# Two-layer image kernel on eight cores: attention products of TensorE as 64x32 tiles, with even and odd heads half a slot apart

## The chip, the cores and the metric

One Trainium2 chip, eight cores; each computes one image of the batch, with no traffic between them. The metric is device time in microseconds of the slowest core, as the median of several executions.

## The reference, cut to what matters

```python
x = _L0_conv_ref(x, ...)   # spectral branches along h and w: rfft, threshold, irfft, linear; then mixed and reweighted
B, H, W, d_model = x.shape          # 8, 56, 56, 128
x_seq = x.reshape(B, H * W, d_model)
scores = jnp.einsum('bhqd,bhkd->bhqk', q, k) / jnp.sqrt(jnp.float32(d_k))   # 8 heads, d_k = 16, 3136 tokens
scores = scores + _spatial_bias_matrix(spatial_bias, H, W)[None, None]      # by |dh| + |dw|
attn = jax.nn.softmax(scores, axis=-1)
ctx = jnp.einsum('bhqk,bhkd->bhqd', attn, v)
out = ctx @ wo + bo                  # then the residual and a layer norm
```

## The kernel before, in words

`front` computes the two spectral branches (L199 forward products, L212 inverse, L226 the linear map, L240 transposes) and, beside it, the bias tables. Thirteen strips of a table by position difference are loaded in five groups by SP (L432). For each strip ScalarE rounds it to f16 (L313, `max_bias`), VectorE writes the rest `bias` = strip - rounded (L404), and POOL copies the rounded part into two 32-row blocks of `bias` (L185). A product with a 64-row identity so adds both parts. SP loads the next strips when those before are split; ScalarE's queue loads the second linear weight matrix (L329) after the eighth product of the first branch.

`layer1` starts with small tables (L1177), mixing on VectorE (L1160 to L1170) and projections (L909 to L916). Then attention runs over 14 chunks n (2 groups of 4 heads x 7 blocks of 448 queries), each in 49 slots; slot s = 49n + i. All scores are held transposed, keys on partitions and 448 queries along the bank. In a slot:

- `maxima` (L832), for chunk n + 1 and more, 54 slots ahead: two units, each four 64x32 products (64 rows contracted, 32 columns out) into one of three banks. VectorE adds the bias and takes the maximum over keys (L1051, with a read of its accumulator). When a chunk's 98 units are there it joins them (L1063, L1066), and at i = 46 a side product (L921) turns them into rows, which ScalarE copies in four casts (L1005) into spare rows of the queries `qs`.
- `biases` (L847): two units, even and odd, of 4 + 4 64x32 products into two banks. Each waits in `emptied` until the unit four places before has left its bank of a ring of four.
- `query_key` (L863): 2 x 4 128x32 products, added to the same banks. The keys `ks` hold the head's 64 rows and, in the other 64, a column that picks the negative maximum from the queries' spare rows, so that one product adds scores and maximum. ScalarE takes exp of each unit's bank (L1015, `weights`) into one of 14 buffers.
- `weigh` (L898), in every second slot and in the first two of a chunk for the chunk before (25 of 49 slots): four 128x32 f32 products (eight records, since an f32 product is recorded twice) of values and weights, added up in one bank over 25 key tiles. After the last tile ScalarE copies the bank (L1023, `copy_context`, i = 2), and the next chunk's first weighing (i = 3) waits for that copy.

The order on TensorE is written out: maxima, biases, scores, then weighing; in slots with weighing biases come before the maxima in the program. A `side` product (Q, K, V, rows, output mix) takes a bank of the same ring. Other engines run through the same slots with semaphores. The first 54 slots (s < 0) have maxima only, beside the last projections; the last 54 have none.

## Time and profile before

| | |
|---|---|
| median of 3 runs (lowest, highest) | 1300.64 us (1300.21, 1301.88) |
| the profiled execution, its own time | 1300.64 us |
| its span, slowest core (all: 1286.1 to 1298.8) | 1298.8 us |
| TensorE products busy | 1215.4 us, 94%, 20074 records |
| VectorE busy | 945.7 us, 73% |
| ScalarE busy | 775.1 us, 60% |
| POOL busy | 120.8 us, 9% |
| L832 / L847 / L863 / L898 busy | 292.8 / 260.1 / 386.8 / 324.2 us |

Times are of the slowest core. Busy time of products is that in which at least one was in flight: up to eight tiles run together, each 0.36 us or longer, so a full engine and one that changes over between groups look alike. The start of one group to the start of the next tells more.

### The profile page before, as it was taken

The page shows a single profiled execution, that of the slowest core. Times are in us where ns is not written, and L with a number is a line of the kernel's source. Part 1 is how long each engine was busy: PE and PEld are TensorE (multiplying, and loading weights), DVE is VectorE, ACT ScalarE, POOL GpSimd, SP SyncE. Part 2 cuts the span into 40 slices and gives each one's busy share as a digit, 9 for nine tenths or more (in the row PEclk, how much of TensorE's full clock was granted, in tenths as well). Part 3 has the DMA queues.
Part 4 walks back from the last instruction along what each step waited for, and adds up shares of the span by engine and source line. Part 5 has one row for each costly group of instructions (what it writes and reads, how often), then busy time and mean ns, then how long its engine had stood idle before and what let it go on. Part 6 is the DMA issues. An engine that isn't in the chain of part 4 may idle for free.

```text
span 1298.8 us, 49076 instructions; the slowest of 8 cores (1286.1 to 1298.8 us)
## 1 busy us (share of the span) xinstructions
PE 1215.4 (94%) x20074; PEld 410.5 (32%) x20074; DVE 945.7 (73%) x3133; ACT 775.1 (60%) x1591; POOL 120.8 (9%) x117
## 2 busy tenths in 40 slices
PE   6799777999999999999999999999999999999995
PEld 3344431322223232323232322223232332323232
DVE  2443577788888888888888888888888888888213
ACT  1122125427677777777777777776767667676772
POOL 0222136400000000000000000000101010020210
PEclk9899865559999999999999999999999999999997
DMA  7826114500000000000000000000000000000000
GB/s 173 156 69 94 49 56 129 135 2 3 3 18 3 14 7 11 10 11 10 10 10 10 11 3 18 3 18 3 18 10 17 10 3 25 3 18 3 17 10 8
DMA packets 33686, 38.38 MB, mean 30 GB/s; under 512 B 8353, under 2 KB 30518, under 8 KB 33334
## 3 DMA queue, kind: packets, MB, share of 16 engines
q1 hardware_dynamic: 32710, 33.50, 10.9%
q8 instruction: 160, 2.62, 0.8%
q10 hardware_dynamic: 752, 1.74, 0.8%
q14 instruction: 64, 0.52, 0.1%
HBM read 26.63 MB, written 8.58 MB: 27 GB/s over the span
## 4 chain that ended last, share of the span: by engine, by line
PE 73%; issue 6%; DVE 5%; ACT 3%; POOL 0%; ACTq 0%; DVEq 0%
PE l_ps L863 24%; PE l_ps L898 19%; PE l_ps L832 13%; PE l_ps L847 12%; ACT qs L1005 2%; PE l_ps L911 1%; DVE neg_max L1063 1%; DVE summed L1051 1%; PE l_ps L914 1%; PE l_ps L926 1%; ACT branch_rows L1015 1%; PE l_ps L930 1%; DVE partial L1051 1%; PE l_ps L927 1%; ACT ctx_raw L1023 0%
## 5 line engine op out<-in xcount | busy, mean ns | idle before, releaser
L1051 DVE CUSTOM_DVE_ANT_0 summed<-l_ps,max_bias 128x448 f16<-128x448 f32 x1372 | 798.3, 622 | 155.3 <-PE l_ps L832 153.1
L1015 ACT ACTIVATE branch_rows<-l_ps 128x448 f32<-128x448 f32 x1372 | 669.0, 542 | 290.1 <-PE l_ps L863 284.9
L863 PE MATMUL l_ps<-qs,ks 128*32 128x448 f16 x5488 | 386.8, 359 | 0.0
L898 PE MATMUL l_ps<-branch_rows,v 128*32 128x448 f32 x2800 | 324.2, 539 | 4.6 <-ACT ctx_raw L1023 4.4
L832 PE MATMUL l_ps<-ks,qs 64*32 64x448 f16 x5488 | 292.8, 371 | 12.5 <-DVE partial L1051 12.1
L847 PE MATMUL l_ps<-bias,id 64*32 64x448 f16 x5488 | 260.1, 356 | 6.7 <-ACT qs L1005 3.6
L832 PEld LDWEIGHTS l_ps<-ks,qs 64*32 64x32 f16 x5488 | 101.4, 90 | 289.5 <-DVE partial L1051 273.8
L863 PEld LDWEIGHTS l_ps<-qs,ks 128*32 128x32 f16 x5488 | 82.9, 94 | 216.9 <-issue 216.9
L847 PEld LDWEIGHTS l_ps<-bias,id 64*32 64x32 f16 x5488 | 77.9, 89 | 159.2 <-issue 121.2
L1051 DVE DVE_READ_ACCUMULATOR2_ANT partial<- 128x1 f32 x1372 | 113.8, 83 | 0.0
L898 PEld LDWEIGHTS l_ps<-branch_rows,v 128*32 128x32 f32 x2800 | 83.0, 110 | 61.9 <-ACT ctx_raw L1023 10.1
L199 PE MATMUL front_ps<-samples,dft 112*112 112x448 f32 x128 | 53.3, 581 | 14.9 <-ACT odd L283 8.1
L226 PE MATMUL front_ps<-mlp_t,dft 112*120 112x448 f32 x128 | 53.1, 575 | 8.3 <-issue 6.2
L754 POOL TENSOR_TENSOR ctx<-ctx_raw,recip 128x448 f32<-128x448 f32 x7 | 8.0, 1140 | 550.0 <-DMA recip<-inverse_scratch 550.0
L185 POOL COPY bias<-max_bias 32x832 f16<-32x832 f16 x26 | 27.1, 1042 | 139.8 <-DVE bias L404 138.7
L766 POOL TENSOR_SCALAR res<-res,moments,newton 128x128 f32<-128x128 f32 x24 | 18.7, 793 | 227.5 <-DVE newton L1147 227.5
L1114 DVE COPY res<-l_ps 128x512 f32<-128x512 f32 x7 | 4.8, 691 | 47.8 <-PE l_ps L930 47.8
L199 PEld LDWEIGHTS front_ps<-samples,dft 112*112 112x112 f32 x128 | 24.3, 192 | 43.4 <-issue 27.5
L306 ACT COPY samples<-front_ps 56x448 f32<-56x448 f32 x16 | 8.4, 525 | 46.0 <-PE front_ps L226 46.0
L226 PEld LDWEIGHTS front_ps<-mlp_t,dft 112*120 112x120 f32 x128 | 24.6, 196 | 34.9 <-issue 32.0
L1005 ACT CAST qs<-l_ps 4x448 f16<-4x448 f32 x56 | 26.5, 519 | 14.4 <-PE l_ps L921 13.9
L404 DVE TENSOR_TENSOR bias<-near,max_bias 128x832 f16<-128x832 f32 x13 | 14.7, 1153 | 26.2 <-ACT max_bias L313 26.2
(106 smaller groups left out, 488.6 us busy)
## 6 DMA issues: line engine op xcount, KB each, us to landing
stacks_scratch<-ctx SPq DMA_DIRECT2D x28, 224.0 KB, 2.5
near<-planes_scratch SPq DMA_DIRECT2D x64, 78.0 KB
qs<-stacks_scratch SPq DMA_DIRECT2D x28, 112.0 KB, 2.7
recip<-inverse_scratch SPq DMA_DIRECT2D x52, 56.0 KB, 2.0
samples<-in_z_h SPq DMA_DIRECT2D x2, 784.0 KB, 9.7
samples<-in_z_w SPq DMA_DIRECT2D x2, 784.0 KB, 16.6
mlp_t<-in_mlp_h_t SPq DMA_DIRECT2D x1, 1568.0 KB, 25.7
x_t_sb<-in_x_t SPq DMA_DIRECT2D x1, 1568.0 KB, 26.5
```

The lines of the kernel that those rows point to most:

```text
L185: nc.gpsimd.tensor_copy(w["bias"][rows, r], w["max_bias"][rows, r]).then_inc(high_copied, 1)
L199: last = nc.tensor.matmul(ps[0:KT, 2 * (1 - odd_half) + im, 0:HALF], dft[:, odd_half, k, c0:c0 + KT], samples[:, r, odd_half, k, :], start ...
L226: last = nc.tensor.matmul(ps[0:GP + W, IB + n % 2, 0:HALF], rec[:, k, pair * 2 * GP:pair * 2 * GP + GP + W], mlp_t[:, k, hf * HALF:(hf + 1 ...
L404: nc.vector.tensor_tensor(block_rows(w["bias"][:, r]), near_rows(r), block_rows(w["max_bias"][:, r]), ALU.subtract).then_inc(strip_split, 1)
L766: last = nc.gpsimd.tensor_scalar(res[:, u, :], res[:, u, :], moments[:, u, 0:1], newton[:, 0, u:u + 1], ALU.subtract, ALU.mult)
L832: last = nc.tensor.matmul(ps[32 * quarter:32 * quarter + 32, bank, 0:CH], qs[n % XB][part, head, first:first + 32], ks[g][part, head, keys ...
L847: nc.tensor.matmul(ps[32 * quarter:32 * quarter + 32, bank_of(unit), 0:CH], id64[part, keys], w["bias"][part, n % NB - bh + NB - 1, NB - 1 ...
L863: last = nc.tensor.matmul(ps[32 * quarter:32 * quarter + 32, bank_of(unit), 0:CH], ks[g][:, heads[h], first:first + 32], qs[n % XB][:, hea ...
L898: last = nc.tensor.matmul(ps[32 * j:32 * j + 32, CB, 0:CH], v[:, v0:v0 + 32], p[unit % PB][:], start=t == 0, stop=t == KTILES - 1, skip_gr ...
L1005: last = nc.scalar.copy(qs[m % XB][beside, j, :], ps[beside, bank, 0:CH])
L1015: nc.scalar.activation(p[unit % PB][:], ps[:, bank_of(unit), 0:CH], ACT.Exp).then_inc(exp_done, 1)
L1051: nc.vector.tensor_tensor_reduce(summed[unit % 2][:], ps[:, AB + unit % MAXIMA, 0:CH], bias.rearrange("p s t -> p (s t)"), 1.0, LOWEST, AL ...
```

## The change

All products of the attention slots have 64 contracted rows. The even and odd heads lie in the two halves of the partitions, so `ks` and `qs` have no spare rows, and the negative maximum is added by a product of its own, `less_maximum`, from `neg_rows` (one copy of all rows, in place of four casts). A slot now issues four groups of eight products, in which a product of one half stands beside one of the other: bias of the even unit with `less_maximum` of the odd unit of the slot before; scores of the even unit with maxima; then weighing, where there is one; `less_maximum` of the even unit with bias of the odd unit; maxima with scores of the odd unit. ScalarE's exponentials follow in that order. The ring of score banks has three, the maxima three, and the context two: weighing takes each half of the keys into its own bank, eight products where there were four, and VectorE adds the second bank to ScalarE's copy (`add_context`), for which the next chunk's weighing and the sums' store wait. The bias tables exist twice, for both halves; VectorE writes them in two instructions for each strip, and POOL sends each group's other half across by two DMAs. The small planes share the second branch's buffer. Long casts and fills for the spare rows go, and V is copied without exchange of quarters (both not shown below).

```diff
@@ -85,7 +85,8 @@
         low = [t[0:KT] for t in low_and_mean]
         y = [sb(f"y{r}", [KT, NK, HALF]) for r in range(2)]
         near = sb("near", [128, STRIPS, STRIP + 8])
-        quarter, mirror, half_plane, plane = sb("quarter", [H, W]), sb("mirror", [W, DIAG]), sb("half_plane", [W, DIAG]), sb("plane", [DIAG, DIAG])
+        quarter, mirror = y[1][0:H, 0, 0:W], y[1][0:W, 1, 0:DIAG]
+        half_plane, plane = y[1][0:W, 2, 0:DIAG], y[1][0:DIAG, 3, 0:DIAG]
         partial = [t[:, 0:W * NB].rearrange("c (w m) -> c w m", m=NB) for t in low_and_mean]
...
@@ -179,11 +180,17 @@
             pool.wait_ge(wo_clear, 1)
-            for r in range(NR):
-                pool.wait_ge(strip_split, r + 1)
-                for rows in (slice(0, 32), slice(BT, BT + 32)):
-                    nc.gpsimd.tensor_copy(w["bias"][rows, r], w["max_bias"][rows, r]).then_inc(high_copied, 1)
-            pool.wait_ge(high_copied, 2 * NR)
+            for strips in GROUPS_OF_STRIPS:
+                for r in strips:
+                    pool.wait_ge(strip_split, 2 * (r + 1))
+                    for within in range(2):
+                        rows = slice(within * BT, within * BT + 32)
+                        nc.gpsimd.tensor_copy(w["bias"][rows, within, r], w["max_bias"][rows, r]).then_inc(high_copied, 1)
+                pool.wait_ge(high_copied, 2 * (strips[-1] + 1))
+                group = slice(strips[0], strips[-1] + 1)
+                for within in range(2):
+                    made, other = slice(within * BT, within * BT + BT), slice((1 - within) * BT, (2 - within) * BT)
+                    pool.dma_start(w["bias"][other, within, group], w["bias"][made, within, group]).then_inc(w["bias_crossed"], 16)
         @block.tensor
...
@@ -364,6 +371,8 @@
                 nc.vector.tensor_tensor(high[0][:], high[0][:], odd[0][:], ALU.mult)
                 link(nc.vector.tensor_tensor(high[1][:], high[1][:], odd[0][:], ALU.mult))
                 after()
+                if n == 2:
+                    dve.wait_ge(planes_kept, BW * 16)
                 for im in range(2):
                     nc.vector.tensor_tensor(y[r][:, im * 2 + jt, :], low[im], high[im][:], ALU.add).then_inc(y_ready, 1)
...
@@ -401,8 +410,10 @@
                 for r in strips:
                     dve.wait_ge(strip_rounded, r + 1)
-                    nc.vector.tensor_tensor(block_rows(w["bias"][:, r]), near_rows(r), block_rows(w["max_bias"][:, r]),
-                                            ALU.subtract).then_inc(strip_split, 1)
+                    for within in range(2):
+                        rows = slice(within * BT + 32, within * BT + BT)
+                        nc.vector.tensor_tensor(block_rows(w["bias"][rows, within, r]), near_rows(r)[rows], block_rows(w["max_bias"][rows, r]),
+                                                ALU.subtract).then_inc(strip_split, 1)
             dve.wait_ge(thr_in, 48)
...
@@ -455,8 +466,10 @@
         XB = 3
         KTILES = 25
-        ks = [sb(f"ks{g}", [128, HG, TOK], F16) for g in range(NG)]
-        qs = [sb(f"qs{i}", [128, HG, CH], F16) for i in range(XB)]
+        ks = [sb(f"ks{g}", [128, HG // 2, TOK], F16) for g in range(NG)]
+        qs = [sb(f"qs{i}", [128, HG // 2, CH], F16) for i in range(XB)]
+        neg_rows = [sb(f"neg_rows{i}", [128, CH], F16) for i in range(2)]
+        pick = sb("pick", [128, HG, 32], F16)
         VSIZE = KTILES * HEADS * VW + 32 - VW
         v = sb("v", [128, VSIZE])
...
@@ -488,8 +501,8 @@
         LAST = N - 1
         ps = ctx.enter_context(nc.psum_tensor("l1_ps", [128, 8, 512], F32))
-        EB, AB, CB = 0, 4, 7
-        RING, MAXIMA = 4, 3
+        EB, AB, CB = 0, 3, 6
+        RING, MAXIMA = 3, 3
...
@@ -806,16 +809,16 @@
...
-            def max_unit(mu):
+            def side_by_side(*products):
+                for quarter in range(4):
+                    for product, unit in products:
+                        product(unit, quarter, ps[32 * quarter:32 * quarter + 32])
+            def max_waits(mu):
...
@@ -826,67 +829,90 @@
                     pe.wait_ge(keys_in[g][kc], 32)
                 if mu >= MAXIMA:
                     pe.wait_ge(max_done, mu - MAXIMA + 1)
-                part, bank, keys = slice(e * BT, e * BT + BT), AB + mu % MAXIMA, slice(kc * CH, (kc + 1) * CH)
-                for quarter in range(4):
-                    head, first = quarter % 2 * 2 + e, bw * BT + quarter // 2 * 32
...
-                for unit in (2 * ep, 2 * ep + 1):
-                    query_key(unit)
+            def maxima(mu, quarter, rows):
+                n, i = divmod(mu // 2, NP)
+                part, pair, first = half_of(mu), quarter % 2, i % NB * BT + quarter // 2 * 32
+                last = nc.tensor.matmul(rows[:, AB + mu % MAXIMA, 0:CH], qs[n % XB][part, pair, first:first + 32],
+                                        ks[n // NB % NG][part, pair, i // NB * CH:(i // NB + 1) * CH], start=True, stop=True)
+                if quarter == 3:
+                    last.then_inc(score_ready, 1)
+            def bias(unit, quarter, rows):
+                n, (t, j) = unit // 98, tile_and_head(unit)
+                bh, bw = key_blocks(t)[quarter // 2]
+                nc.tensor.matmul(rows[:, bank_of(unit), 0:CH], id64[half_of(j), j % 2 * 32:j % 2 * 32 + 32],
+                                 w["bias"][half_of(j), quarter % 2, n % NB - bh + NB - 1, NB - 1 - bw:2 * NB - 1 - bw, :],
+                                 start=True, stop=True)
+            def query_key(unit, quarter, rows):
+                n, (t, j) = unit // 98, tile_and_head(unit)
+                pair = j // 2 if t < 24 else quarter // 2
+                first = token0(*key_blocks(t)[quarter // 2]) + quarter % 2 * 32
+                nc.tensor.matmul(rows[:, bank_of(unit), 0:CH], ks[n // NB % NG][half_of(j), pair, first:first + 32],
+                                 qs[n % XB][half_of(j), pair, :], start=False, stop=True, skip_group_check=True)
+            def less_maximum(unit, quarter, rows):
+                n, (t, j) = unit // 98, tile_and_head(unit)
+                head = j if t < 24 else quarter // 2 * 2 + j
+                last = nc.tensor.matmul(rows[:, bank_of(unit), 0:CH], pick[half_of(j), head, :], neg_rows[n % 2][half_of(j), :],
+                                        start=False, stop=True, skip_group_check=True)
+                if quarter == 3:
+                    last.then_inc(exp_ready, 1)
+            def slot(s):
+                even, odd = 2 * s, 2 * s + 1
+                to_come = 2 * (s + AHEAD)
+                if s < 0:
+                    products = [(maxima, mu) for mu in (to_come - 1, to_come) if mu >= 0]
+                    for _, mu in products:
+                        max_waits(mu)
+                    side_by_side(*products)
+                    return
+                if s == 0:
+                    pe.wait_ge(w["bias_crossed"], 2 * len(range(0, NR, 3)) * 16)
+                products = []
+                if s < N * NP:
+                    emptied(pe, even)
+                    products.append((bias, even))
+                if s:
+                    products.append((less_maximum, odd - 2))
+                side_by_side(*products)
+                products = []
+                if s < N * NP:
+                    products.append((query_key, even))
+                if to_come - 1 < 2 * N * NP:
+                    max_waits(to_come - 1)
+                    products.append((maxima, to_come - 1))
+                side_by_side(*products)
+                for where in weighed_at(s):
+                    weigh(*where)
+                if s < N * NP:
+                    emptied(pe, odd)
+                    if s % NP == 0:
+                        pe.wait_ge(rows_copied, s // NP + 1)
+                    side_by_side((less_maximum, even), (bias, odd))
+                    products = [(query_key, odd)]
+                    if to_come < 2 * N * NP:
+                        max_waits(to_come)
+                        products.insert(0, (maxima, to_come))
+                    side_by_side(*products)
             def weigh(n, t):
                 g = n // NB % NG
                 if t == 0:
                     if n:
-                        pe.wait_ge(ctx_copied, n)
+                        pe.wait_ge(ctx_added, n)
                     else:
                         pe.wait_ge(folded_in, 17)
...
@@ -894,9 +920,11 @@
                 pe.wait_ge(exp_done, last_unit(n, t) + 1)
                 for j in range(HG):
                     unit = n * 98 + unit_at[t, j if t < 24 else j % 2]
-                    v0 = (t * HEADS + head_place(g * HG + j)) * VW
-                    last = nc.tensor.matmul(ps[32 * j:32 * j + 32, CB, 0:CH], v[:, v0:v0 + 32], p[unit % PB][:],
-                                            start=t == 0, stop=t == KTILES - 1, skip_group_check=True)
+                    v0 = (t * HEADS + g * HG + j) * VW
+                    for half in range(2):
+                        keys = half_of(half)
+                        last = nc.tensor.matmul(ps[32 * j:32 * j + 32, CB + half, 0:CH], v[keys, v0:v0 + 32], p[unit % PB][keys, :],
+                                                start=t == 0, stop=t == KTILES - 1, skip_group_check=True)
                 last.then_inc(pv_done, 1)
...
@@ -937,15 +965,14 @@
                 side(*what)
             for s in slots:
                 n, i = divmod(s, NP)
-                if s < 0:
-                    maxima(s + AHEAD)
-                elif n < N:
-                    scores(s, s + AHEAD)
-                for where in weighed_at(s):
-                    weigh(*where)
+                if s <= N * NP:
+                    slot(s)
+                else:
+                    for where in weighed_at(s):
+                        weigh(*where)
                 if s == N * NP + I_SPREAD:
-                    pe.wait_ge(ctx_copied, N)
+                    pe.wait_ge(ctx_added, N)
                     nc.tensor.matmul(ps[:, CB, 0:CH], spread[:], ctx_raw[LAST % 2][:], start=True, stop=True).then_inc(sums_spread, 1)
                 for what in sides_at(s):
...
                     last.then_inc(v_copied, 1)
                 elif what == SIDE_ROWS:
                     act.wait_ge(side_ready, number + 1)
-                    if m == 0:
-                        act.wait_ge(beside_set[2], 2 * XB)
-                    if m >= XB:
...
-                            last = nc.scalar.copy(qs[m % XB][beside, j, :], ps[beside, bank, 0:CH])
-                    last.then_inc(rows_copied, 1)
+                    if m >= 2:
+                        act.wait_ge(exp_ready, (m - 1) * NP * 2)
+                    nc.scalar.copy(neg_rows[m % 2][:], ps[:, bank, 0:CH]).then_inc(rows_copied, 1)
...
@@ -1024,13 +1038,11 @@
             for what in first_sides:
                 side(*what)
-            for j in range(HG):
-                pick_maxima(nc.scalar.copy, 0, j)
             for s in slots:
                 n, i = divmod(s, NP)
-                if 0 <= s < N * NP:
-                    weights(2 * s)
-                    weights(2 * s + 1)
+                for unit in (2 * s - 1, 2 * s):
+                    if 0 <= unit < 2 * N * NP:
+                        weights(unit)
                 if n >= 1 and i == 2:
                     copy_context(n - 1)
                 for what in sides_at(s):
@@ -1064,6 +1076,11 @@
                                             AX.X, ALU.max, negate=True).then_inc(neg_ready, 1)
                 dve.wait_ge(neg_ready, n * 5 + 4)
                 nc.vector.tensor_copy(neg_max[:, :, BT:BT + HG], neg_max[:, :, 0:HG]).then_inc(neg_ready, 1)
+            def add_context(k):
+                dve.wait_ge(ctx_copied, k + 1)
+                nc.vector.tensor_tensor(ctx_raw[k % 2][:], ps[:, CB + 1, 0:CH], ctx_raw[k % 2][:], ALU.add).then_inc(ctx_added, 1)
...
@@ -1175,6 +1192,9 @@
             for j in range(HG):
                 head, sum_row = slice(32 * j, 32 * j + 32), 32 * j + DK
                 nc.vector.tensor_copy(spread[:, head], w["ident"][:, sum_row:sum_row + 1].broadcast_to([128, 32]))
+            for j in range(HG):
+                one = j % 2 * BT + j
...
@@ -1187,11 +1207,13 @@
                 n, i = divmod(s, NP)
                 mp = s + AHEAD
-                if mp < N * NP:
-                    maximum(2 * mp)
-                    maximum(2 * mp + 1)
-                    if (mp + 1) % NP == 0:
-                        join(mp // NP)
+                for unit in (2 * mp - 1, 2 * mp):
+                    if 0 <= unit < 2 * N * NP:
+                        maximum(unit)
+                        if unit % 98 == 97:
+                            join(unit // 98)
+                if n >= 1 and i == 2:
+                    add_context(n - 1)
                 if n >= 1 and i == 13:
```

## Rows read from the trace of the kernel before

**Rows 1.** One stretch: its us, busy PE, PEld, DVE, ACT, POOL; clock, DMA, GB/s

```profile
700.00:800.00 100.00, 97.48 (x1958) 29.45 (x1962) 83.46 (x288) 71.56 (x148) 1.14 (x1) 1.00 0.04 10
```

**Rows 2.** Timeline of one pair of slots: start, length, what ran, idle before

```profile
523.85 0.38 PE L832 MATMUL l_ps<-ks,qs 64*32 64x448 f16 x8
...
524.05 0.37 PE L847 MATMUL l_ps<-bias,id 64*32 64x448 f16 x8
...
524.35 0.56 PE L863 MATMUL l_ps<-qs,ks 128*32 128x448 f16 x8
524.78 1.98 ACT L1015 ACTIVATE branch_rows<-l_ps 128x448 f32<-128x448 f32 x4 [0.77 <-PE l_ps L863]
...
524.85 0.38 PE L847 MATMUL l_ps<-bias,id 64*32 64x448 f16 x8
...
525.35 0.56 PE L863 MATMUL l_ps<-qs,ks 128*32 128x448 f16 x8
...
525.74 0.92 PE L898 MATMUL l_ps<-branch_rows,v 128*32 128x448 f32 x8
...
526.59 0.38 PE L832 MATMUL l_ps<-ks,qs 64*32 64x448 f16 x8
```

**Rows 3.** The exponentials of line 1015: durations in ns, least, median, most

```profile
L1015 ACT ACTIVATE branch_rows<-l_ps x1372: 516/543/579, 292.0 to 1276.4; 128x448 f32<-128x448 f32 x196
```

**Rows 4.** Timeline at a chunk's maxima rows, and the same place a chunk later

```profile
636.69 0.98 ACT L1015 ACTIVATE branch_rows<-l_ps 128x448 f32<-128x448 f32 x2 [0.76 <-PE l_ps L863]
...
636.76 0.38 PE L921 MATMUL l_ps<-id,neg_max 128*128 128x64 f16 x7
...
637.38 0.38 PE L847 MATMUL l_ps<-bias,id 64*32 64x448 f16 x8 [0.24 <-ACT branch_rows L1015]
...
637.69 1.91 ACT L1005 CAST qs<-l_ps 4x448 f16<-4x448 f32 x4
...
639.74 0.38 PE L847 MATMUL l_ps<-bias,id 64*32 64x448 f16 x8 [0.24 <-ACT qs L1005]
...
706.73 0.35 PE L921 MATMUL l_ps<-id,neg_max 128*128 128x64 f16 x6
```

**Rows 5.** Timeline where the context is copied

```profile
645.88 0.54 ACT L1023 COPY ctx_raw<-l_ps 128x448 f32<-128x448 f32 x1
...
646.47 0.58 PE L898 MATMUL l_ps<-branch_rows,v 128*32 128x448 f32 x4 [0.33 <-ACT ctx_raw L1023]
```

**Rows 6.** Timeline after a join of the maxima

```profile
634.08 0.08 DVE L1051 DVE_READ_ACCUMULATOR2_ANT partial<- 128x1 f32 x1
...
634.22 0.37 PE L832 MATMUL l_ps<-ks,qs 64*32 64x448 f16 x4 [0.46 <-DVE partial L1051]
```

**Rows 7.** TensorE's timeline in the ramp, where only maxima are made

```profile
210.16 0.56 PE L832 MATMUL l_ps<-ks,qs 64*32 64x448 f16 x4 [0.37 <-DVE partial L1051]
...
272.68 12.00 PE L832 MATMUL l_ps<-ks,qs 64*32 64x448 f16 x88 [0.37 <-DVE partial L1051]
```

**Rows 8.** VectorE's timeline at the start of layer 1

```profile
175.48 1.46 DVE L1177 COPY spread<-ident_sb 128x32 f32<-128x32 f32 x4
...
179.09 0.62 DVE L1164 TENSOR_TENSOR recip<-l_ps,recip 128x448 f32<-128x448 f32 x1 [0.76 <-PE l_ps L909]
```

**Rows 9.** TensorE's timeline in the slots without maxima, one pair

```profile
1234.43 0.38 PE L847 MATMUL l_ps<-bias,id 64*32 64x448 f16 x8
...
1236.79 0.38 PE L847 MATMUL l_ps<-bias,id 64*32 64x448 f16 x8
```

**Rows 10.** The front: timelines of VectorE, of ScalarE and of TensorE

```profile
86.76 3.58 DVE L404 TENSOR_TENSOR bias<-near,max_bias 128x832 f16<-128x832 f32 x3 [7.63 <-ACT max_bias L313]
...
108.94 0.89 ACT L313 CAST max_bias<-near 128x832 f16<-128x832 f32 x1 [7.14 <-DMA near<-planes_scratch]
...
111.68 4.85 PE L226 MATMUL front_ps<-mlp_t,dft 112*120 112x448 f32 x8 [2.10 <-DVE samples L377]
...
137.91 17.41 PE L226 MATMUL front_ps<-mlp_t,dft 112*120 112x448 f32 x40 [5.56 <-issue]
```

More of the change, by code:

```diff
@@ L532, in key_blocks @@
             return [(NB - 1, NB - 1)] * 2
-        def pick_maxima(copy, g, j):
-            beside, one = slice((1 - j % 2) * BT, (2 - j % 2) * BT), (1 - j % 2) * BT + j
-            copy(ks[g][beside, j, :], w["ident"][beside, one:one + 1].broadcast_to([BT, TOK])).then_inc(beside_set[g], 1)
         token0 = lambda bh, bw: (bh * NB + bw) * BT
@@ L793, in _ @@
             pool.wait_ge(tables_set, 4)
-            for e in range(2):
-                beside = slice((1 - e) * BT, (2 - e) * BT)
-                for q in qs:
-                    nc.gpsimd.memset(q[beside, e::2, :], 0.0).then_inc(beside_set[2], 1)
-                pool.wait_ge(beside_set[2], (e + 1) * XB)
             for s in slots:
@@ L828, in max_unit @@
                     pe.wait_ge(max_done, mu - MAXIMA + 1)
-                part, bank, keys = slice(e * BT, e * BT + BT), AB + mu % MAXIMA, slice(kc * CH, (kc + 1) * CH)
-                for quarter in range(4):
-                    head, first = quarter % 2 * 2 + e, bw * BT + quarter // 2 * 32
-                    last = nc.tensor.matmul(ps[32 * quarter:32 * quarter + 32, bank, 0:CH], qs[n % XB][part, head, first:first + 32],
-                                            ks[g][part, head, keys], start=True, stop=True)
@@ L834, in max_unit @@
-                last.then_inc(score_ready, 1)
-            def biases(ep):
-                n = ep // NP
-                for unit in (2 * ep, 2 * ep + 1):
-                    emptied(pe, unit)
-                for quarter in range(4):
-                    for unit in (2 * ep, 2 * ep + 1):
-                        t, j = tile_and_head(unit)
-                        bh, bw = key_blocks(t)[quarter // 2]
-                        keys = within_block(quarter, j)
-                        part = slice(2 * keys.start, 2 * keys.start + BT)
-                        nc.tensor.matmul(ps[32 * quarter:32 * quarter + 32, bank_of(unit), 0:CH], id64[part, keys],
-                                         w["bias"][part, n % NB - bh + NB - 1, NB - 1 - bw:2 * NB - 1 - bw, :], start=True, stop=True)
```

82 lines of the change are left out of this document (22 added, 60 removed).

## The prediction

> **What bounds the kernel now.** I read first the busy shares over a stretch of the attention part, then the TensorE timeline of one pair of slots, then the places where TensorE stands still, then the projection part and the front. In the stretch [rows 1] TensorE is busy 97% at a granted clock of 1.00 (the 2.4 GHz level), VectorE 83%, ScalarE 72%. "Busy" hides what costs here: the timeline [rows 2]. A slot without weighing takes 1.00 us (bias 0.20, maxima 0.20 with 0.10 more before the next group, scores 0.50), a slot with weighing 1.74 (0.20 + 0.30 + 0.39 + 0.85), a pair 2.74 (523.85 to 526.59). Eight 64x32 products fill the array in one pass of 0.20. Eight 128x32 products take two waves. From 64x32 to 128x32 the next group starts 0.30 after the last, not 0.20; back to 64x32 it takes 0.50 and 0.85 where 0.39 and 0.75 would be the array's work. So four changes of tile shape cost about 0.10 each, 0.41 a pair. From scores to weighing, both 128x32, nothing is lost (0.39). ScalarE needs 0.54 for an exponential [rows 3], and waits for TensorE before each group of four (0.77, the same rows). So TensorE's order of work is the bound, not ScalarE or VectorE.
>
> **The new pair of slots.** A slot becomes four passes of eight 64x32 products; I call them G1 (bias of the even unit, maximum subtraction of the odd unit before), G2 (scores even, maxima), G3 (subtraction even, bias odd), G4 (scores odd, maxima), with the weighing between G2 and G3 in every second slot. It is 16 products of 64 rows instead of 8 of 128 (records: 16 to follow in the same 0.75). Array work alone: 8 passes x 0.20 + 0.75 = 2.35 a pair. The changes of shape are gone: 2.74 - 2.35 = 0.39 to gain.
>
> But the ring of score banks shrinks from four to three and an exponential now needs its unit's G1 or G3. Unit u+3 takes the bank of u, and its bias product sits in the same pass as the subtraction of u+2. So the pass that completes u+2 can't start until the exponential of u has ended: one slot later. That round trip: pass start to exponential start 0.43 for four products (524.35 to 524.78 [rows 2]), 0.45 with the eighth as the last; exponential 0.54 [rows 3]; from its end to the next bias product 0.14. The last is from [rows 4]: the pair of exponentials starts at 636.69, its first ends at 637.23 (0.54), the bias product starts at 637.38; the four casts end at 637.69 + 1.91 = 639.60, the bias product starts at 639.74. Sum 1.13 for a slot that would take 0.80 without weighing; with it, 1.55, and the wait is hidden. Two exponentials follow each other by 0.44 (0.98 for two less 0.54), 0.04 more than the 0.40 between two completing passes, so the second finishes at 0.45 + 0.44 + 0.54 = 1.43 after the first pass, and its successor starts at 1.57. Then follow G1's and G2's two passes (0.40) and the weighing (0.75) to the next G3: **2.72 a pair**, against 2.74. Nearly all the gain is turned into a wait of TensorE for ScalarE.
>
> The other end of that handover: from the end of the context copy (645.88 + 0.54 = 646.42) to the weighing product is 0.05 [rows 5], from VectorE (634.08 + 0.08) to the maxima 0.06 [rows 6]. I take 0.14, since the new waits stand before the same bias product; 0.05 is the lower end.
>
> Maxima: VectorE takes 12.00 / 22 = 0.545 a unit back to back (88 products are 22 units [rows 7]), four are 2.18 of 2.72; three banks in both kernels. It stays covered; if the pair fell to 2.35 it would have 0.17 left.
>
> **A chunk of 49 slots** now takes 706.73 - 636.76 = 69.97 [rows 4]: 25 x 1.74 + 24 x 1.00 = 67.5, and 2.5 in three interruptions. New: 24 pairs x 2.72 + one more weighing slot 1.55 = 66.8. The interruptions:
> - Maxima rows: now 1.1 (bank and four casts of 1.91 together on ScalarE [rows 4]). One copy of about 0.54 replaces them, but with three banks the side product waits for the exponential just before: 0.7.
> - Joining the maxima: TensorE idles 0.46 now [rows 6]; 0.7 with what follows. VectorE gets one unit in ahead of it, and slots stand in slack: 0.25.
> - Context: ScalarE copies, TensorE waits 0.33 [rows 5], 0.5 in the slot. New: the copy is queued behind the exponential of slot 2, whose own pass starts 0.73 after G1 (round trip), so it ends 2.16 after G1; VectorE adds the second bank, 0.62 by the add from PSUM in [rows 8]; 2.9 with handovers. The weighing would have started at 1.53. Behind it stand G3 and G4, and behind the add VectorE's next maxima. Price 1.4.
>
> 66.8 + 2.35 + 0.15 unassigned in both = 69.3: -0.65 a chunk. Maxima run to slot 632 of 686, 12.9 chunks: **-8.5**.
>
> **The last 54 slots** have no maxima. The pair is 2.36 now (1234.43 to 1236.79 [rows 9]), new it keeps 2.72, since the round trip has no maxima in it: 26 pairs x 0.36 = +9.4; interruptions +0.5: **+9.9**.
>
> **Front.** VectorE's subtraction of a strip, 1.2 each (3.58 for three [rows 10]), is done twice, on 32 rows of each half: the same length per instruction. The load of later strips waits for them on SP's queue: +3.6 there. ScalarE's cast at 108.94 waits for that load, VectorE's subtraction for the cast, then one doubled half (+1.2) stands before the copy that the product at 111.68 waits for. After that product the second weight matrix is loaded, and TensorE idles 5.56 for it until 137.91. So the delay passes on whole. POOL's ten new transfers (2.8 MB in all) run beside these loads: 0 to +5, I take +2; and +0.4 for strip 12. **+7**, between +3 and +12. POOL's own copies gain waits and issues, hidden, as the crossed tables are first read when the slots begin. The planes lie in the second branch's buffer, kept long before it is written: nothing. SP's queue otherwise moves nothing.
>
> **Start of layer 1.** Four small copies on VectorE, 1.46 for the like four [rows 8], ahead of the first product: **+1.5**. The four long casts on ScalarE and POOL, six fills and most copies of V go; TensorE and VectorE set the pace there, so nothing. In the ramp two units of maxima are issued together and wait for both banks; at the lower clock there a product takes 0.56 [rows 7], not 0.37, so VectorE idles some 0.13 for each of a dozen pairs: **+2**. **End**: one context add, **+0.7**.
>
> Sum: -8.5 + 9.9 + 7 + 1.5 + 2 + 0.7 = +12.6. The profiled execution took 1300.64, span 1298.8, equal to the median: **1313**. By the uncertain front and handovers its own range is 1300 to 1326.
>
> **Rivals.**
> - *Short handover* (0.25). It is 0.05, as in [rows 5, 6]; the pair is 2.63, 0.09 x 310 = -28 in the main part, -2 in the tail: 1283. For it: two of the three kinds of waits. Against: four waits before a bias product all show 0.14.
> - *The gaps stay* (0.12): they belong to a product that adds to a bank just written, or the sixteen weighing products with their loads don't fit in 0.75. Then two passes and the weighing, which no wait hides, cost 0.1 to 0.2 more a pair: 1347 to 1382. Against: scores to bias takes 0.50 too, and that bank is fresh.
> - *Instruction feed* (0.10): a pair goes from 112 to 160 product and load records (56 to 80 each). Now they come every 24.5 ns, and the short bursts could be from the queue. It decides above 17 ns a record (2.72 / 160); at 20 the pair is 3.20, +165: 1478; at 24.5, +400.
> - *No wait* (0.03): something lets TensorE run ahead, the pair is 2.35: 13 x 24 x 0.37 = -115, 1198.
>
> The feed has a rule that speaks against this change. The pair above has 56 product records in 2.74, 49 ns each [rows 2]. The Trainium skill, "TensorE: Matmul & The Clock Gate", section "Step-by-step: what each phase is for", has firmware spend about 62 ns per matmul when hardware decoding is off. By that a pair would be 80 x 62 = 4.96 us as an estimate, and the trace is already below that rate, so it disagrees.
>
> **How the numbers follow.** Forecast 0.50, rivals 0.25, 0.12, 0.10, 0.03. A measurement of this kernel can tell about 0.2% (2.6 us) from no change. Faster: the short handover, no wait, and 0.02 of the forecast's spread: 0.30. Same: 0.09, the forecast's lower edge. Slower: 0.61. The range takes in the short handover with some front, and the lower gap case: 1280 to 1350; it leaves out the feed, most of the gap case and "no wait".
>
> **What would show it.** The pair of slots on TensorE's timeline: 2.72, with two idle stretches in the slot without weighing, 0.33 and 0.04, before bias and released by ScalarE; slot with weighing 1.55 without one. VectorE's idle time ended by maxima grows. The context wait 1.4; first weighing slot some 12 later than now. Wrong if the pair differs by over 0.05, if loads or products show gaps that no engine released, if passes of eight don't take 0.20, or if TensorE still waits for maxima.

## The result, and the profile after

| | before | after |
|---|---|---|
| median, us | 1301.26 (4 runs from 1300.21) | 1280.76 (4 runs from 1276.72) |
| ratio, 95% interval | | 0.9838 (0.9811 to 0.9865) |
| profiled execution: time / span, us | 1300.64 / 1298.8 | 1278.85 / 1277.1 |

In some of these kernels one or two runs were disturbed and are 4% to 11% longer (here 1379.89 before and 1364.0 after): the medians include such runs, the ratios leave them out. The change made the kernel 1.6% faster. The prediction had said 1313, slower; 1280.76 lies at the lower edge of its range (1280 to 1350), which took in the short handover with a late front, but the direction was missed. From the page of the kernel after: its busy line, its chain that ended last, and two of its groups (line, engine, operation, shapes and count, then busy us, mean ns, then the idle time before the group and what ended it):

```profile
PE 1121.8 (88%) x28362; PEld 487.1 (38%) x28362; DVE 951.7 (75%) x3164; ACT 742.9 (58%) x1501; POOL 113.6 (9%) x117
...
PE 60%; ACT 14%; issue 6%; DVE 6%; POOL 0%; DVEq 0%; ACTq 0%
...
L1029 ACT ACTIVATE branch_rows<-l_ps 128x448 f32<-128x448 f32 x1372 | 677.6, 543 | 258.8 <-PE l_ps L862 237.5
...
L862 PEld LDWEIGHTS l_ps<-neg_rows,pick 64*32 64x32 f16 x5488 | 159.0, 90 | 264.2 <-ACT branch_rows L1029 260.0
```

ScalarE stands in the chain with 14%: the exponential waits for the pass that subtracts the maximum (L862), and that pass for the exponential, as forecast. What is new is the length of the loop. TensorE's timeline of one pair (a row for the first product of each pass; L862 opens G3, L837 opens G4, L846 opens G1, L855 opens G2):

```profile
590.59 0.36 PE L862 MATMUL l_ps<-neg_rows,pick 64*32 64x448 f16 x1
590.78 0.35 PE L837 MATMUL l_ps<-ks,qs 64*32 64x448 f16 x1
591.02 0.36 PE L846 MATMUL l_ps<-bias,id 64*32 64x448 f16 x1
591.22 0.35 PE L855 MATMUL l_ps<-qs,ks 64*32 64x448 f16 x1
591.41 0.94 PE L926 MATMUL l_ps<-branch_rows,v 64*32 64x448 f32 x16
592.16 0.35 PE L862 MATMUL l_ps<-neg_rows,pick 64*32 64x448 f16 x1
...
593.19 0.36 PE L862 MATMUL l_ps<-neg_rows,pick 64*32 64x448 f16 x1
```

and ScalarE's timeline of the same stretch:

```profile
589.99 2.03 ACT L1029 ACTIVATE branch_rows<-l_ps 128x448 f32<-128x448 f32 x4 [0.58 <-PE l_ps L862]
592.59 1.59 ACT L1029 ACTIVATE branch_rows<-l_ps 128x448 f32<-128x448 f32 x3 [0.58 <-PE l_ps L862]
```

The pair is 593.19 - 590.59 = 2.60 (2.74 before [rows 2]). G3 at 592.16, the exponential 0.43 later at 592.59, its end after 0.54 at 593.13, the next G3 at 593.19: the handover is 0.06, not 0.14. The second exponential of the first group ends at 589.99 + 0.98 = 590.97, and G1 follows at 591.02: 0.05. A pass takes 0.19, and the weighing 592.16 - 591.41 = 0.75 with nothing lost on either side. In the stretch shown 80 product records come in 2.60 us, 32 ns each (49 before [rows 2]), with as many loads.

The whole span, by four marks on TensorE's timelines of all cores: the last product of the front (low_and_mean with threshold), the first and the last product for the maxima rows ([rows 4] show one of them), the end. Median of the eight cores, us:

| kernel | front ends | to first rows product | to the last (13 chunks) | to the end |
|---|---|---|---|---|
| before | 164.3 | 114.0 | 922.7 | 88.4 |
| after | 179.0 | 121.9 | 876.6 | 95.0 |
| tables made once | 179.9 | 122.4 | 876.4 | 94.8 |
| tables made once, moved late | 172.6 | 122.9 | 876.6 | 94.7 |
| maxima one by one in the ramp | 178.5 | 111.9 | 876.1 | 94.9 |
| one sum bank, ring of four | 179.6 | 121.9 | 851.7 | 89.3 |
| all together | 167.9 | 112.1 | 852.5 | 89.5 |

The slowest cores of the two profiles differ by +10.1, +8.1, -46.5 and +6.6: together -21.7, the difference of the spans. So the chunks gave back 46, and the three other parts took 25.

### The profile page after: what moved, and what is told of

The parts are those of the page before. It is cut to its first block, busy times and chain, and to the rows that moved or that the text cites. A ratio compares the mean times of both kernels' runs of the same rounds, so it can differ in the third digit from the quotient of the medians.

```text
span 1277.1 us, 64965 instructions; the slowest of 8 cores (1268.2 to 1277.1 us)
## 1 busy us (share of the span) xinstructions
PE 1121.8 (88%) x28362; PEld 487.1 (38%) x28362; DVE 951.7 (75%) x3164; ACT 742.9 (58%) x1501; POOL 113.6 (9%) x117
## 4 chain that ended last, share of the span: by engine, by line
PE 60%; ACT 14%; issue 6%; DVE 6%; POOL 0%; DVEq 0%; ACTq 0%
PE l_ps L926 20%; PE l_ps L862 15%; ACT branch_rows L1029 14%; PE l_ps L837 7%; PE l_ps L846 7%; PE l_ps L855 5%; PE l_ps L939 1%; DVE neg_max L1075 1%; PE l_ps L942 1%; DVE summed L1063 1%; DVE ctx_raw L1083 1%; PE l_ps L954 1%; PE l_ps L958 1%; ACT ctx_raw L1037 1%; PE l_ps L955 1%
## 5 line engine op out<-in xcount | busy, mean ns | idle before, releaser
L862 PE MATMUL l_ps<-neg_rows,pick 64*32 64x448 f16 x5488 | 510.3, 355 | 34.7 <-ACT branch_rows L1029 7.4
L837 PE MATMUL l_ps<-ks,qs 64*32 64x448 f16 x5488 | 498.6, 365 | 33.5 <-DVE partial L1063 33.3
L846 PE MATMUL l_ps<-bias,id 64*32 64x448 f16 x5488 | 514.1, 355 | 0.2 <-ACT branch_rows L1029 0.2
L855 PE MATMUL l_ps<-qs,ks 64*32 64x448 f16 x5488 | 507.4, 350 | 5.4 <-DVE partial L1063 5.4
L926 PE MATMUL l_ps<-branch_rows,v 64*32 64x448 f32 x5600 | 333.0, 537 | 14.6 <-DVE ctx_raw L1083 14.6
L862 PEld LDWEIGHTS l_ps<-neg_rows,pick 64*32 64x32 f16 x5488 | 159.0, 90 | 264.2 <-ACT branch_rows L1029 260.0
L846 PEld LDWEIGHTS l_ps<-bias,id 64*32 64x32 f16 x5488 | 157.5, 90 | 122.9 <-ACT branch_rows L1029 91.9
L837 PEld LDWEIGHTS l_ps<-ks,qs 64*32 64x32 f16 x5488 | 148.9, 91 | 144.2 <-DVE partial L1063 137.4
L855 PEld LDWEIGHTS l_ps<-qs,ks 64*32 64x32 f16 x5488 | 152.5, 91 | 30.7 <-DVE partial L1063 11.0
L926 PEld LDWEIGHTS l_ps<-branch_rows,v 64*32 64x32 f32 x5600 | 94.4, 107 | 59.0 <-DVE ctx_raw L1083 20.1
```

The source lines that it names most:

```text
L837: last = nc.tensor.matmul(rows[:, AB + mu % MAXIMA, 0:CH], qs[n % XB][part, pair, first:first + 32], ks[n // NB % NG][part, pair, i // NB ...
L846: nc.tensor.matmul(rows[:, bank_of(unit), 0:CH], id64[half_of(j), j % 2 * 32:j % 2 * 32 + 32], w["bias"][half_of(j), quarter % 2, n % NB - ...
L855: nc.tensor.matmul(rows[:, bank_of(unit), 0:CH], ks[n // NB % NG][half_of(j), pair, first:first + 32], qs[n % XB][half_of(j), pair, :], st ...
L862: last = nc.tensor.matmul(rows[:, bank_of(unit), 0:CH], pick[half_of(j), head, :], neg_rows[n % 2][half_of(j), :], start=False, stop=True, ...
L926: last = nc.tensor.matmul(ps[32 * j:32 * j + 32, CB + half, 0:CH], v[keys, v0:v0 + 32], p[unit % PB][keys, :], start=t == 0, stop=t == KTI ...
```

## The experiments

Medians beside the kernel before on the same chips (1301 to 1302). The edits are made to the kernel after. "One run" marks a time that was taken only once.

**The order of two waits.** Two kernels add one more wait to each bias product, on a semaphore that has long been at its value. They differ only in whether the wait for the exponential (`emptied`) stands behind it or ahead of it.

```
                 if s < N * NP:
+                    pe.wait_ge(score_ready, 1)    # e1: ahead; in e2 behind emptied
                     emptied(pe, even)
...
                 if s < N * NP:
+                    pe.wait_ge(score_ready, 1)
                     emptied(pe, odd)
```

> The changed kernel with a wait that is always satisfied (a score semaphore at 1) put ahead of each wait for a score bank, so that the wait that blocks is the second of two before its group. Theory A (the 0.14 us handover of the rows before belongs to a blocking wait that stands behind another one, the 0.05 us to one that is the only or the first one): the two handovers in a slot without weighing grow by 0.09 each, the pair of slots from 2.60 to about 2.78, the span by about 0.18 x 320 = 50 to 60 us. Theory B (0.14 belonged to what stood around it there, the 128x128 products or the casts): pair 2.60, span unchanged within 5 us.

> The changed kernel with the same always satisfied wait put behind each wait for a score bank, so that the blocking wait is the first of two. Theory A: handover 0.05, pair 2.60, span unchanged. If it is two waits as such that cost 0.09, whatever their order: pair 2.78 as in the run before. Theory B: unchanged.

Blocking wait second: 1348.12 (one run). Blocking wait first: 1280.8 (one run), the time of the kernel after. TensorE's and ScalarE's timeline of the first:

```profile
612.54 0.35 PE L862 MATMUL l_ps<-neg_rows,pick 64*32 64x448 f16 x1 [0.16 <-ACT branch_rows L1031]
...
614.55 1.68 ACT L1031 ACTIVATE branch_rows<-l_ps 128x448 f32<-128x448 f32 x3 [0.57 <-PE l_ps L862]
615.24 0.35 PE L862 MATMUL l_ps<-neg_rows,pick 64*32 64x448 f16 x1 [0.18 <-ACT branch_rows L1031]
...
615.64 0.09 PEld L846 LDWEIGHTS l_ps<-bias,id 64*32 64x32 f16 x1 [0.27 <-issue]
615.67 0.35 PE L846 MATMUL l_ps<-bias,id 64*32 64x448 f16 x1
```

The exponential ends at 615.09 and its successor starts at 615.24, 0.15 later; the second ends at 615.53, G1 starts at 615.67: 0.14. In the other order the same stretch reads

```profile
592.56 1.59 ACT L1031 ACTIVATE branch_rows<-l_ps 128x448 f32<-128x448 f32 x3 [0.58 <-PE l_ps L862]
...
593.16 0.09 PEld L862 LDWEIGHTS l_ps<-neg_rows,pick 64*32 64x32 f16 x1 [0.54 <-ACT branch_rows L1031]
```

with 593.10 to 593.16, 0.06. The two kernels issue the same instructions and the same waits; only the order differs. So 0.14 is no property of a bias product or of ScalarE, but of a wait that blocks behind another one. That fits what the kernel before has at [rows 4]: two `emptied`, of the slot's two units, stand before its bias products, and the second one blocks. The context's wait [rows 5] is alone in blocking first, and showed 0.05. The clean pair of the slower kernel is 2.70 (612.54 to 615.24), 0.10 more, which is 0.10 x 343 = 34 us of its 67. It was expected at 2.78, with 0.09 for each of two handovers; but only one of them lies on the way of a pair (0.43 + 0.44 + 0.54 + one handover + 0.38 + 0.75), so the 50 to 60 us expected for the span were right in size by chance.

The other half of the 67 us are irregular stretches. Between the starts of two weighings, from 400 to 1150 us, 241 of 278 intervals are 2.59 to 2.63 in the kernel after. In the slower kernel 144 of 258 are 2.68 to 2.74 and 76 more lie between 2.75 and 3.4. What those are stays open. So the lengthened handover is shown for the clean pair, and not for the whole 67 us.

**The ring of score banks and the banks of the sums.** The change took one score bank for a second bank of sums. Three kernels move that bank: one sum bank (four 128x32 products again, no add on VectorE) with a ring of four; the same with a ring of three; two sum banks with a ring of four, the bank taken from the maxima.

```
-        EB, AB, CB = 0, 3, 6
-        RING, MAXIMA = 3, 3
+        EB, AB, CB = 0, 4, 7      # one sum bank; two: 0, 4, 6
+        RING, MAXIMA = 4, 3       # 3, 3 for the ring alone; 4, 2 with two sum banks
...
-                    for half in range(2):
-                        keys = half_of(half)
-                        last = nc.tensor.matmul(ps[32 * j:32 * j + 32, CB + half, 0:CH], v[keys, v0:v0 + 32], p[unit % PB][keys, :],
-                                                start=t == 0, stop=t == KTILES - 1, skip_group_check=True)
+                    last = nc.tensor.matmul(ps[32 * j:32 * j + 32, CB, 0:CH], v[:, v0:v0 + 32], p[unit % PB][:],
+                                            start=t == 0, stop=t == KTILES - 1, skip_group_check=True)
...
-                if n >= 1 and i == 2:
-                    add_context(n - 1)
```

> The changed kernel with weighing as before (four 128x32 products into one context bank, no add on VectorE) and the bank so freed given to the scores: ring of four. Theory (the ring of three sets the pair by ScalarE's round trip, 1.03 + 0.44 us): the wait goes, the pair is 8 passes of 0.19 + 0.75 + two changes of tile shape of 0.10 = 2.47 against 2.60; with the context wait 0.9 shorter a chunk is some 4 us shorter, total about 1230. Rival (the round trip is no bound, the passes or VectorE's maxima are): the pair rises by the two shape changes to 2.7 or stays at 2.60, total 1280 to 1310.

> As the run with one context bank, but the ring of score banks stays at three (the freed bank is unused), so the two differ in the ring alone. Theory (ScalarE's round trip of 1.03 + 0.44 sets the slot without weighing, and the two changes of tile shape around the weighing, 0.11 + 0.14, add to it): pair 1.47 + 0.38 + 0.11 + 0.89 = 2.85, total about 1345. Rival (the gain of the run with four banks came from the context, not from the ring): pair 2.52 as there, total about 1250.

> The changed kernel with 64x32 weighing and two context banks, but four banks for scores and two for maxima. The exponentials' round trip goes, VectorE's takes its place: 0.42 to its start, 0.62, 0.06 back, one slot: the slot without weighing takes 1.11, the second unit 0.55 behind, pair about 2.78, total about 1335. If VectorE's round trip did not bind: pair 2.27, total about 1180.

One bank, ring of four: 1248.25 (1245.28 to 1299.93), ratio 0.9580 (0.9507 to 0.9654). One bank, ring of three: 1357.44 (one run, expected 1345). Two banks, two for the maxima: 1357.21 (one run). TensorE's timeline of the first of them:

```profile
590.47 0.36 PE L862 MATMUL l_ps<-neg_rows,pick 64*32 64x448 f16 x1
...
591.80 0.35 PE L855 MATMUL l_ps<-qs,ks 64*32 64x448 f16 x1
592.10 0.96 PE L924 MATMUL l_ps<-branch_rows,v 128*32 128x448 f32 x8
592.99 0.36 PE L862 MATMUL l_ps<-neg_rows,pick 64*32 64x448 f16 x1
```

Seven passes of 0.19, 0.30 from the eighth to the weighing, and 0.89 for the weighing, where 0.19 and 0.75 would do without a change of tile shape. So the two changes cost 0.11 and 0.14, and nothing waits for ScalarE. The pair is 2.52, expected 2.47; the 0.05 over 343 pairs is 17 of the 18 us by which the total missed the expected 1230. With a ring of three:

```profile
611.05 0.35 PE L855 MATMUL l_ps<-qs,ks 64*32 64x448 f16 x1
611.35 0.96 PE L924 MATMUL l_ps<-branch_rows,v 128*32 128x448 f32 x8
612.24 0.36 PE L862 MATMUL l_ps<-neg_rows,pick 64*32 64x448 f16 x1
...
613.28 0.36 PE L862 MATMUL l_ps<-neg_rows,pick 64*32 64x448 f16 x1
...
615.11 0.36 PE L862 MATMUL l_ps<-neg_rows,pick 64*32 64x448 f16 x1
```

612.24 to 615.11 is 2.87, expected 2.85: the slot without weighing has the 1.04 of the round trip again, and 0.30 + 0.89 stand uncovered behind it. So in this order of work the second bank of sums is worth 2.87 - 2.61 = 0.26 a pair, and the fourth score bank 2.87 - 2.52 = 0.35. The change bought the smaller of the two with the larger. The bank can't come from the maxima either:

```profile
612.53 0.94 PE L926 MATMUL l_ps<-branch_rows,v 64*32 64x448 f32 x16
...
613.28 0.35 PE L862 MATMUL l_ps<-neg_rows,pick 64*32 64x448 f16 x1
...
614.04 0.35 PE L862 MATMUL l_ps<-neg_rows,pick 64*32 64x448 f16 x1
614.60 0.36 PE L837 MATMUL l_ps<-ks,qs 64*32 64x448 f16 x1 [0.18 <-DVE partial L1063]
...
615.34 0.94 PE L926 MATMUL l_ps<-branch_rows,v 64*32 64x448 f32 x16
```

The maxima's pass at 614.60 starts only 0.56 after the pass before it, released by VectorE, and the pair is 2.81 (612.53 to the next weighing at 615.34), expected 2.78: the maxima's own round trip takes ScalarE's place. The total is 22 us above the expected 1335. The same two banks also slow the first 54 slots, where the first rows product comes 22 us later after the front than in the kernel after (144 against 122, median of the cores); the expectation had no term for that.

**The ramp.** One kernel issues the two units of maxima before the first slots one after the other, each with its own wait.

```
-                    for _, mu in products:
-                        max_waits(mu)
-                    side_by_side(*products)
+                    for product in products:
+                        max_waits(product[1])
+                        side_by_side(product)
```

> The changed kernel with the units of maxima in the first 54 slots issued one after the other, each behind its own wait, as in the kernel before. If issuing two together (0.84 of TensorE idle for each pair, 1.42 a pair where VectorE needs 1.09) is what made the ramp longer: from layer 1's first product to the first rows of maxima 5 to 6 us less, total about 1275. If not: unchanged.

1265.87 (1263.59 to 1270.46), ratio 0.9726 (0.9693 to 0.9759): -15 by the medians, of which the stretch itself shows 10; 5 to 6 were expected. TensorE's and VectorE's timelines of the kernel after show why:

```profile
269.30 0.57 PE L837 MATMUL l_ps<-ks,qs 64*32 64x448 f16 x8
270.71 0.57 PE L837 MATMUL l_ps<-ks,qs 64*32 64x448 f16 x8 [0.84 <-DVE partial L1063]
272.13 0.57 PE L837 MATMUL l_ps<-ks,qs 64*32 64x448 f16 x8 [0.84 <-DVE partial L1063]
```

```profile
271.35 0.62 DVE L1063 CUSTOM_DVE_ANT_0 summed<-l_ps,max_bias 128x448 f16<-128x448 f32 x1 [0.23 <-PE l_ps L837]
271.90 0.08 DVE L1063 DVE_READ_ACCUMULATOR2_ANT partial<- 128x1 f32 x1
271.90 0.62 DVE L1063 CUSTOM_DVE_ANT_0 summed<-l_ps,max_bias 128x448 f16<-128x448 f32 x1
```

Two units come every 1.41 us, where VectorE needs 2 x 0.545 = 1.09 [rows 7]: the third bank is free, but a joint wait can't use it. Issued singly:

```profile
268.61 0.93 PE L837 MATMUL l_ps<-ks,qs 64*32 64x448 f16 x12
269.91 1.65 PE L837 MATMUL l_ps<-ks,qs 64*32 64x448 f16 x12 [0.37 <-DVE partial L1063]
```

where VectorE runs a unit each 0.545. The stretch from the front to the first rows product falls from 121.9 to 111.9. That is what the row explains: on the slowest core of the kernel after, 33 pairs come at 1.41 before the first rows product, and 33 x 0.32 = 10.6.

**The front.** One kernel makes each bias strip by one subtraction on 128 rows instead of two on 32 each. Another also puts the copies between the halves, ten transfers of POOL beside the loads, into two after the front.

```
-                    for within in range(2):
-                        rows = slice(within * BT + 32, within * BT + BT)
-                        nc.vector.tensor_tensor(block_rows(w["bias"][rows, within, r]), near_rows(r)[rows], block_rows(w["max_bias"][rows, r]),
-                                                ALU.subtract).then_inc(strip_split, 1)
+                    nc.vector.tensor_tensor(block_rows(w["bias"][:, 0, r]), near_rows(r), block_rows(w["max_bias"][:, r]),
+                                            ALU.subtract).then_inc(strip_split, 1)
...
             pool.wait_ge(tables_set, 4)
+            for within in range(2):                      # the second kernel only
+                made, other = slice(within * BT, within * BT + BT), slice((1 - within) * BT, (2 - within) * BT)
+                pool.dma_start(w["bias"][other, 1], w["bias"][made, 0]).then_inc(w["bias_crossed"], 16)
```

> The changed kernel with the bias tables indexed by own and crossed half, so that VectorE splits a strip in one instruction on all 128 partitions again (13, not 26) and SP's wait for the next strips ends as early as before; POOL's copies and the ten transfers across stay. If the doubled subtraction is the cost of the front: the first branch's last products and the loads behind it come 5 to 8 us earlier, layer 1 starts 6 to 8 us earlier (it starts 10.1 later than in the kernel before), total about 1273. If the transfers across are the cost: the start stays within 2 us, total unchanged.

> The run with the tables split in one instruction, and in addition the tables' other halves sent across in two transfers in layer 1's ramp, not in ten beside the front's loads. If these transfers are what delays the front's loads: layer 1 starts about 9 us earlier, at 174 to 176 as in the kernel before, total about 1270. Rival (the load of the second weight matrix is late for another reason): start stays at 183 to 185.

Once: 1277.34 (1274.05 to 1280.83), ratio 0.9823 (0.9769 to 0.9877), not to be told from the kernel after: the first reading was missed, the second one (total unchanged) came out. Once and late: 1272.53 (1272.20 to 1275.30), ratio 0.9780 (0.9759 to 0.9800). TensorE's timeline of the front in the kernel after, core 3:

```profile
121.41 6.18 PE L233 MATMUL front_ps<-mlp_t,dft 112*120 112x448 f32 x8 [3.36 <-DVE samples L386]
...
143.93 10.95 PE L233 MATMUL front_ps<-mlp_t,dft 112*120 112x448 f32 x24 [0.62 <-issue]
```

and with the tables made once, the same core:

```profile
114.38 4.93 PE L233 MATMUL front_ps<-mlp_t,dft 112*120 112x448 f32 x8 [4.30 <-DVE samples L386]
...
141.18 19.38 PE L233 MATMUL front_ps<-mlp_t,dft 112*120 112x448 f32 x38 [4.41 <-issue]
```

On this core the product after which the second matrix is loaded came 7.0 us earlier and the load began 8.2 earlier (119.4 instead of 127.6), but the products that need the matrix came only 2.7 earlier: the load took 21.6 instead of 16.1 us. By the medians of the eight cores the product came 4.4 earlier (113.8 instead of 118.2), the load began 4.8 earlier, and the matrix was there 1.5 later. What VectorE saved was given back at the transfer.

With the copies moved, the front ends 6.4 earlier than in the kernel after by the median of the cores (13 to 20 on cores 1, 3 and 7), and about 5 earlier on the slowest core, between the two readings of the expectation. The last kernel below has the same front, and there it ends 11.1 earlier. So of the +14.7 that the front took by that median, POOL's copies beside the loads carry 6 to 11; two profiles of one front differ by that much. Copies moved with the subtractions kept double was not tried, and neither what is behind the rest.

**All together.**

> All edits together: the weighing as four 128x32 products into one bank with a ring of four score banks, maxima issued one by one at the start of layer 1, tables made once by VectorE, two of the table transfers put after the front. If the three gains lie in different stretches they add: from the kernel after, -32.5 for the ring and bank (measured alone), -15 for the start of layer 1, -8 for the front: about 1225, range 1220 to 1235, with a pair of 2.52 and the first maxima-rows product near 280. Rival (the gains overlap, since an earlier start of the ramp waits for the same late matrices or transfers): 1235 to 1248, and the first maxima-rows product later than 285.

1232.46 (1229.60 to 1370.46), ratio 0.9467 (0.9447 to 0.9488): faster than both kernels, 5.3% below the one before, and within the expected range. The expected 1225 was missed by 7 us. By the medians of the cores in the table the gains do add: 30, 11 and 6 alone make 47, and together they are 50. What is missing lies on the slowest core, whose first rows product is at 288.3 (expected near 280) where the other seven have 273.2 to 283.1, and in the 15 us that the sum had for the ramp. From its page:

```profile
PE 1142.0 (93%) x25562; PEld 459.1 (37%) x25562; DVE 923.1 (75%) x3137; ACT 706.8 (57%) x1501; POOL 105.5 (9%) x109
```

## Why the prediction was wrong, step by step

- **What bounds the kernel, and the passes.** Right, but for one reading that leaves the sum as it is: in the slot without weighing at [rows 2] the 0.20 belongs to the maxima, which come first, and the 0.30 to the bias. Passes of eight took 0.19, the sixteen weighing products 0.75, and the changes of shape were gone. The kernel with one sum bank confirms their price from the other side: 0.11 and 0.14. *The gaps stay* and *instruction feed* did not happen. The records came at 16 ns (160 in 2.60, loads with them). The Trainium skill, "TensorE: Matmul & The Clock Gate", section "Step-by-step: what each phase is for", has firmware spend about 62 ns per matmul with hardware decoding off; at 32 ns a product, the trace is further below that rate than before, so that rate bounds neither kernel. No run here shows how the products were decoded.
- **The round trip: the step that failed.** "I take 0.14, since the new waits stand before the same bias product." It was 0.05 to 0.06. The other terms (0.43 to 0.45, 0.54, 0.44) were right within 0.02, and that a wait for ScalarE takes the place of the gaps was right too: the pair is 1.03 + 0.44 + 0.38 + 0.75 = 2.60 instead of 2.72. Of the 0.12 the handover is 0.08; the start of the exponential (0.43, not 0.45) and the two passes (0.38, not 0.40) are 0.02 each. The rows of four waits had shown 0.14, but all four were of one kind, a second wait behind a first; the product was the same and the position of the wait was not. The rival *short handover* (2.63, 1283, chance 0.25) is what happened. That its total came so close is in part luck: the pair was 0.03 shorter still, some 9 us, and front and ramp took 8 more than forecast.
- **The chunk.** 24 x 2.60 + 1.57 = 64.0, forecast 66.8. The interruptions were right as a sum. Maxima rows and the join together: 0.95 forecast; that pair took 3.54 (633.87 to 637.41) against 2.61, so 0.93. The context's slot is the last three rows:

```profile
633.87 0.35 PE L862 MATMUL l_ps<-neg_rows,pick 64*32 64x448 f16 x1
...
635.90 0.38 PE L949 MATMUL l_ps<-id,neg_max 128*128 128x64 f16 x7
...
637.41 0.35 PE L862 MATMUL l_ps<-neg_rows,pick 64*32 64x448 f16 x1
...
642.56 0.36 PE L862 MATMUL l_ps<-neg_rows,pick 64*32 64x448 f16 x1
...
644.69 0.99 PE L926 MATMUL l_ps<-branch_rows,v 64*32 64x448 f32 x16 [1.12 <-DVE ctx_raw L1083]
645.46 0.35 PE L862 MATMUL l_ps<-neg_rows,pick 64*32 64x448 f16 x1
```

  (TensorE's timeline after.) The context's slot takes 2.90 (642.56 to 645.46), 1.33 above the 1.57 of another, forecast 1.4. From one chunk's rows product to the next it is 702.25 - 635.90 = 66.35, forecast 69.3; over all thirteen chunks -46.5 instead of -8.5. Of these 38 the pair explains 13 x 24 x 0.12 = 37.
- **The last 54 slots.** The pair stays that of the round trip, as forecast, and costs 26 x (2.61 - 2.36) = 6.5 instead of 9.4; measured to the end +6.6, forecast 9.9 + 0.7.
- **The front.** +7 forecast, +10.1 between the slowest cores, +14.7 between the medians: within or above the stated range of 3 to 12. The forecast's slowest core was a late one already. The doubled subtraction did what was forecast up to the product before the load: 4.8 later by the forecast, 4.4 by the kernel that makes the tables once. But "So the delay passes on whole" failed: taking that delay away gained nothing at the front's end. The transfers, costed at +2, carry 6 to 11.
- **The start of layer 1 and the ramp.** +3.5 forecast, +8.1 measured. The idle time of 0.13 a pair was estimated from the length of a product; the row shows a pair at 1.41 instead of 1.09, a whole round trip for two units at once, 0.32 a pair, and it happened 33 times, not a dozen.
- **The sum.** 1313 - 38 (chunks) - 4 (last slots and end) + 3 (front) + 5 (layer 1 and ramp) = 1279, against 1278.85 in the profiled execution. Of the 42 us in the first two terms the handover alone is 0.08 x 338 pairs = 27.

## What to carry to other kernels

Before a handover between engines is priced from a row, look at what stands in front of the waiting instruction: here a wait that blocks first cost 0.05 us and one that blocks behind another 0.14, and in a loop limited by a round trip that decided the sign. Where the order is free, put the wait that will block first, and no satisfied one ahead of it; here this was measured for TensorE waiting for ScalarE. When a change trades one buffer for another, price both by the loop they sit in: the second bank of sums was worth 0.26 a pair, the score bank that it took 0.35, and undoing that half of the change gave more than the change itself.

## What was not expected of the hardware

- A wait that is already satisfied costs TensorE 0.08 to 0.09 us a handover when it stands ahead of the one that blocks (0.14 to 0.15 against 0.05 to 0.06), and nothing measurable behind it. For the whole kernel the two orders are 1348.12 and 1280.8 us, half of it not explained by the handover.
- TensorE takes 160 product and load records in 2.60 us, 16 ns each, at a granted clock of 1.00.
- A second matrix whose load began 8.2 us earlier on one core was there 2.7 us earlier, and by the medians of the cores one that began 4.8 earlier was there 1.5 later. Work taken off VectorE in a stretch that ends on a transfer gave nothing.
